# A matmul network in split precision: seven-product pairs 5, 6, 8, 10 to 18 in place of 4, 6, 8 to 18

## Chip, cores and metric

The kernel runs on one core of a Trainium2 chip. The metric is the device time in microseconds (us) of one execution; lower is better.

## What is computed

```
out1 = white_features @ w_in.T + b_in          # 512 x 5120 @ 5120 x 256
out2 = black_features @ w_in.T + b_in
x = clip(concatenate([out1, out2], axis=1), 0, 1)
x = clip(x @ w_h1.T + b_h1, 0, 1)              # 512 -> 32
x = clip(x @ w_h2.T + b_h2, 0, 1)              # 32 -> 32
y = x @ w_out.T + b_out                        # 32 -> 1
```

All inputs are float32. Nearly all work is in the first layer.

## The kernel before

The host lays weights and both feature arrays side by side as `features`, 5120 rows of 256 + 512 + 512 columns. The 5120 rows are cut into 20 *pairs* of two tiles with 128 rows each; a pair is one buffer of 128 partitions by 2560 columns (`raw`, four slots, pair p in slot p % 4). Results of the first layer gather in four PSUM banks (`x_acc`), one for each side and each half of the 256 hidden units.

TensorE multiplies float32r values, and each value is split in two: `hi` is the rounded copy (ScalarE, `high_part`, L248), `lo` is raw minus hi (VectorE, `low_part`, L321, or L351 for a whole plain pair at once). A product is taken three times: hi·hi, hi·lo and lo·hi. `hi` and `lo` share six part slots, handed out in the order of pairs: one slot for a plain pair, two for a seven-product pair (`part_slots`). `slots_free_at[p]` is the number of pairs that TensorE must have finished (`pairs_used`) before pair p may write its slots.

A *plain* pair ("P" in `KINDS`) takes 2 tiles x 4 banks x 3 = 24 matmuls of 512 columns (L454). A *seven-product* pair ("S") is a Strassen scheme over the two tiles and two halves: 7 x 3 = 21 matmuls (L507). For this VectorE first makes ten sums and differences in `sums` (L372, L375, L379, L382, L383), ScalarE writes their high parts in two halves (L294, L296), and VectorE their low part in one instruction over 2560 columns (L395, semaphore `sums_lo`). In `strassen_pair` TensorE first waits for `plain_hi`, does two products, waits for `plain_lo`, does two, waits for `sums_hi`, does five, waits for `sums_lo` and then does five with the low part of the sums' features, two with the low weights of the plain part, and five with the low part of the sums' weights.

For pairs in `by_dma` the low part of the weights isn't made on VectorE: ScalarE writes a rounded and negated copy of the weights into `lo` (`negated_weights`, L255), and GpSimd's queue adds the raw weights onto it with an accumulating DMA (L444). ScalarE writes the negated weights of pairs p + 1 and p + 2 within its block of a seven-product pair p; they wait for that pair's raw data and for `pairs_used`.

Orders. Each engine works through the pairs in turn, and every engine's program is in a fixed order. SyncE loads the tiles of pairs 0 to 3 and the two halves of pair 4 one by one, and from pair 5 on each pair by one DMA (L232), issued when VectorE has ended the plain low parts of the pair four before. Pairs 0 and 1 run by `early_tile`, 2 and 3 by `tile`, plain pairs from 5 on by `features_pair` (low weights last). Pair 4, the first seven-product pair, has extra steps for its first half: L366 makes one sum of it, and `half_hi` and `half_lo` tell of its first parts. The last pair (19) is taken bank by bank, and before each bank VectorE joins in the seven-product results (`join`, L401).

Of the kernel before, what the change touches and what calls it, by code (L numbers as in the profile page):

```python
# [8 lines left out]
ALU = mybir.AluOpType  # L9
ACT = mybir.ActivationFunctionType  # L10

P = 128
TC = 2
RAW_SLOTS = 4
# [3 lines left out]
WARM_UP_COLUMNS = 8 * (512,) + 2 * (128,)  # L18
BY_TILE = 6

# [4 lines left out]

KINDS = "PPPPSPSPSPSPSPSPSPSP"


def columns(*sizes):
# [5 lines left out]
A11, A21, B12, B11, A12, A22, B22, B21 = columns(P, P, 512, 512, P, P, 512, 512)  # L40
SC, D1, SB, D2, SA, D3, SD, D4 = columns(P, 512, P, 512, P, 512, P, 512)

PLAIN = (A11, slice(B11.start, B21.stop))
PLAIN_FEATURES = (B11, slice(B22.start, B21.stop))
PLAIN_0, PLAIN_1 = (A11, B11), slice(A12.start, B21.stop)


def build(nc, features, params, bias_rows, out):
    n_features, width = features.shape
    batch = out.shape[0]  # L50
    pairs, pair_width = n_features // (P * TC), width * TC
# [27 lines left out]
    strassen = [p for p in range(pairs) if KINDS[p] == "S"]  # L79
    first_s, last_s = strassen[0], strassen[-1]  # L80
    final = last_s + 1
    assert first_s == RAW_SLOTS and final == pairs - 1 and KINDS[last_s - 1] == "P"

    BANKS = (2, 0, 3, 1)
    part_slots, taken = [], 0
    for kind in KINDS:
# [4 lines left out]
    slots_free_at = [max([q + 1 for q in range(p) if set(part_slots[q]) & set(part_slots[p])], default=0)  # L91
                     for p in range(pairs)]
# [2 lines left out]
        return TC * KINDS[EARLY:p].count("P") + t + 1  # L95


    by_dma = [p for p in range(first_s, pairs) if KINDS[p] == "P" or p in strassen[2:]]

    def of_kind(p):  # L100
        return [q for q in by_dma if KINDS[q] == KINDS[p]]
# [1 line left out]
    def landings(p):  # L103
        return 16 * (of_kind(p).index(p) // 2 + 1)

    assert not slots_free_at[first_s]
    for kind in "PS":
        same = [p for p in by_dma if KINDS[p] == kind]
        for p, q in zip(same, same[2:]):
# [8 lines left out]
    with ExitStack() as ctx:  # L118
# [6 lines left out]
        def sem(name):  # L125
            return ctx.enter_context(nc.semaphore(name))
# [42 lines left out]
        hi_ready = sem("hi_ready")  # L169
        lo_ready = sem("lo_ready")  # L170
        half_loaded = sem("half_loaded")
        half_hi = sem("half_hi")
        half_lo = sem("half_lo")
        plain_hi = sem("plain_hi")
        plain_lo = sem("plain_lo")
        sums_hi = sem("sums_hi")
# [31 lines left out]
        def at(t, cols):  # L208
            return slice(t * width + cols.start, t * width + cols.stop)

        @block.sync
        def _(sp):
            for part in (0, 2):
                cols = FIRST_PARTS[part]
                sp.dma_start(raw[0][:, cols], pair_dram[0, :, cols]).then_inc(first_loaded[part], 16)
            for n in range(1, RAW_SLOTS * TC):
                p, t = divmod(n, TC)
                sp.dma_start(raw[p][:, at(t, ALL)], pair_dram[p, :, at(t, ALL)]).then_inc(tile_loaded[n - 1], 16)

            for p in range(RAW_SLOTS, pairs):  # L220
                s = p % RAW_SLOTS
                if p - RAW_SLOTS < EARLY:
                    sp.wait_ge(early_lo, 2 * ((p - RAW_SLOTS) * TC + 1))
                elif KINDS[p - RAW_SLOTS] == "P":
                    sp.wait_ge(lo_ready, tiles_split(p - RAW_SLOTS, TC - 1))
                else:
                    sp.wait_ge(plain_lo, 2 * strassen.index(p - RAW_SLOTS) + 2)
                if p == first_s:
                    sp.dma_start(raw[s][:, at(0, ALL)], pair_dram[p, :, at(0, ALL)]).then_inc(half_loaded, 16)
                    sp.dma_start(raw[s][:, at(1, ALL)], pair_dram[p, :, at(1, ALL)]).then_inc(pair_loaded[s], 16)  # L230
                else:
                    sp.dma_start(raw[s][:, :], pair_dram[p]).then_inc(pair_loaded[s], 16)  # L232

            sp.dma_start(par[:, :], params).then_inc(params_loaded, 16)
            sp.dma_start(h1_bias[:, :], bias_rows[0, 0:P].rearrange("(p c) -> p c", c=1)).then_inc(biases_loaded, 16)
            sp.dma_start(h2_bias[:, :], bias_rows[0, P:2 * P].rearrange("(p c) -> p c", c=1)).then_inc(biases_loaded, 16)
            sp.dma_start(y_bias[:, :], bias_rows[0, 2 * P:2 * P + quarters].rearrange("(p c) -> p c", c=1)).then_inc(biases_loaded, 16)

            sp.wait_ge(y_ready, 2)
            sp.dma_start(out_dram, y[:, :]).then_inc(y_stored, 16)  # L240
            sp.wait_ge(y_stored, 16)

        @block.scalar
        def _(act):
            act.dma_start(raw[0][:, WHITE_1], pair_dram[0, :, WHITE_1]).then_inc(first_loaded[1], 16)

            def high_part(s, r, cols, signal):
                act.activation(hi[s][:, cols], raw[r][:, cols], ACT.Copy).then_inc(signal, 1)  # L248
# [17 lines left out]

            for p in range(EARLY, pairs):
                r = p % RAW_SLOTS
                if p == first_s:
                    act.wait_ge(half_loaded, 16)  # L270
                    for cols in PLAIN_0:
                        high_part(part_slots[p][0], r, cols, half_hi)
                if p >= RAW_SLOTS:
                    act.wait_ge(pair_loaded[r], loads(p))
                if slots_free_at[p] and p not in by_dma:
                    act.wait_ge(pairs_used, slots_free_at[p])
                if KINDS[p] == "P":
                    for t in range(TC):
                        if p < RAW_SLOTS:
                            act.wait_ge(tile_loaded[p * TC + t - 1], 16)  # L280
                        high_part(part_slots[p][0], r, at(t, ALL), hi_ready)
                else:
                    plain, summed = part_slots[p]
                    made = 5 * strassen.index(p) + 1
                    if p == first_s:
                        act.activation(hi[plain][:, PLAIN_1], raw[r][:, PLAIN_1], ACT.Copy).then_inc(plain_hi, 2)
                    else:
                        for cols in PLAIN:
                            high_part(plain, r, cols, plain_hi)

                    if p != first_s:
                        negated_weights(p + 1)
                    act.wait_ge(sums_made, made + 3)
                    act.activation(hi[summed][:, 0:D2.stop], sums[:, 0:D2.stop], ACT.Copy).then_inc(sums_hi, 1)  # L294
                    act.wait_ge(sums_made, made + 5)
                    act.activation(hi[summed][:, D2.stop:D4.stop], sums[:, D2.stop:D4.stop], ACT.Copy).then_inc(sums_hi, 1)  # L296
                    if p == first_s:
                        negated_weights(p + 1)
                    elif p != last_s:
                        negated_weights(p + 2)  # L300
# [18 lines left out]
        def _(dve):  # L319
            def low_part(s, r, cols, signal, n=1):  # L320
                dve.tensor_tensor(lo[s][:, cols], raw[r][:, cols], hi[s][:, cols].bitcast(F32),  # L321
                                  ALU.subtract).then_inc(signal, n)
# [16 lines left out]
            for p in range(EARLY, pairs):  # L339
# [13 lines left out]
                else:  # L353
                    plain, summed = part_slots[p]
                    k = strassen.index(p)
                    made = 5 * k + 1
                    x = raw[r]
                    by_tile = x[:, :].rearrange("p (t n) -> p t n", t=TC)
                    apart = B22.start - B11.start
# [1 line left out]
                    b12_twice = x[:, B12].rearrange("p (u v) -> p u v", u=1).broadcast_to([P, 2, batch])  # L361
                    if k:
                        dve.wait_ge(sums_lo, k)
                    else:
                        dve.wait_ge(half_loaded, 16)
                        dve.tensor_tensor(sums[:, D1], x[:, B11], x[:, B12], ALU.add).then_inc(sums_made, 1)  # L366
                        for n, cols in enumerate(PLAIN_0):
                            dve.wait_ge(half_hi, n + 1)
                            low_part(plain, r, cols, half_lo)
                    dve.wait_ge(pair_loaded[r], loads(p))  # L370
                    by_half = sums[:, :].rearrange("p (u v) -> p u v", u=2)
                    dve.tensor_tensor(by_half[:, :, SC], x[:, A11.start:A21.stop].rearrange("p (u v) -> p u v", u=2),  # L372
                                      by_tile[:, :, A21], ALU.subtract).then_inc(sums_made, 1)
                    if k:
                        dve.tensor_tensor(by_half[:, :, D1], b11_b22, b12_twice, ALU.add).then_inc(sums_made, 1)  # L375
                    else:
                        dve.tensor_tensor(sums[:, D3], x[:, B22], x[:, B12], ALU.add).then_inc(sums_made, 1)
                    dve.wait_ge(sums_made, made + 2)
                    dve.tensor_tensor(sums[:, SB.start:D2.stop], sums[:, SC.start:D1.stop], x[:, A22.start:B22.stop],  # L379
                                      ALU.add).then_inc(sums_made, 1)  # L380
# [4 lines left out]
                    if slots_free_at[p]:  # L385
                        dve.wait_ge(pairs_used, slots_free_at[p])
                    dve.wait_ge(plain_hi, 2 * k + 2)
                    if k:
                        for cols in (PLAIN_FEATURES if p in by_dma else PLAIN):
                            low_part(plain, r, cols, plain_lo)  # L390
                    else:
                        low_part(plain, r, PLAIN_1, plain_lo, 2)
                    dve.wait_ge(sums_made, made + 5)
                    dve.wait_ge(sums_hi, 2 * k + 2)
                    dve.tensor_tensor(lo[summed][:, :], sums[:, :], hi[summed][:, :].bitcast(F32),  # L395
# [53 lines left out]
        def _(pe):  # L449
# [52 lines left out]
            def strassen_pair(p):  # L502
# [14 lines left out]
                    return end  # L517

                k = strassen.index(p)
                if first:  # L520
                    pe.wait_ge(half_hi, 2)
                pe.wait_ge(plain_hi, 2 * k + 2)
                seven(q1, hi, A11, hi, B11, plain, plain, start=first)
                seven(c11, hi, A12, hi, B21, plain, plain)
                if first:
                    pe.wait_ge(half_lo, 2)
                pe.wait_ge(plain_lo, 2 * k + 2)
                seven(q1, hi, A11, lo, B11, plain, plain)
                seven(c11, hi, A12, lo, B21, plain, plain)
# [134 lines left out]
```

## Time and profile before

| | us |
|---|---|
| three runs | 115.15, 116.93, 117.58 (median 116.93) |
| profiled execution | 115.09 |
| its span, first to last instruction | 113.3 |

| engine | busy us | share of span | instructions |
|---|---|---|---|
| TensorE matmul | 110.0 | 97% | 508 |
| TensorE weight load (beside the matmuls) | 88.5 | 78% | 508 |
| VectorE | 102.3 | 90% | 110 |
| ScalarE | 73.9 | 65% | 82 |
| GpSimd | 15.5 | 14% | 18 |

How to read it: times are from the start of the span. PE is TensorE, PEld its weight loads, DVE VectorE, ACT ScalarE, POOL GpSimd, SP SyncE; a q behind a name is its queue. A matmul of 512 columns is listed with about 0.39 us, since matmuls are pipelined; they follow each other every 0.227 us. A share of busy time is an average; what a step is worth is told by which wait ends last there.

### The profile page before, as it was taken

How to read it: one execution, taken by the hardware profiler on the slowest of the kernel's cores; microseconds unless marked ns; L12 is line 12 of the kernel's file. 1: busy time of each engine (PE TensorE's matmuls, PEld its weight loads, DVE VectorE, ACT ScalarE, POOL GpSimd, SP SyncE). 2: the span in 40 equal slices, each digit the busy share in tenths (PEclk: the TensorE clock that was granted, in tenths of full speed). 3: DMA queues.
4: the chain of work that ended last, by engine and by line, in shares of the span. 5: the costliest groups of instructions: out<-in, count | busy, mean ns of one | idle time of the engine just before them, and what ended most of it. 6: DMA issues, size and time to landing. Idle time of an engine off the chain costs nothing.

```text
span 113.3 us, 1341 instructions
## 1 busy us (share of the span) xinstructions
PE 110.0 (97%) x508; PEld 88.5 (78%) x508; DVE 102.3 (90%) x110; ACT 73.9 (65%) x82; POOL 15.5 (14%) x18
## 2 busy tenths in 40 slices
PE   7999999999999999999999999999999999999982
PEld 2488888888888888888888888888888888888851
DVE  0566899999999999999999999999999999999972
ACT  4448876499749928992994699199559919631101
POOL 0000000004123030303023030303303030000000
PEclk9999999999999999999999999999999999999999
DMA  2999999999999997999999999999999915000000
GB/s 61 411 369 410 416 425 439 414 427 423 379 353 287 308 268 222 254 351 326 350 284 319 328 286 302 312 294 281 393 325 348 160 16 81 0 0 0 0 6 1
DMA packets 8150, 30.11 MB, mean 266 GB/s; under 512 B 972, under 2 KB 4816, under 8 KB 6224
## 3 DMA queue, kind: packets, MB, share of 16 engines
q1 hardware_dynamic: 4192, 26.22, 61.2%
q0 software_dynamic: 3808, 3.67, 20.9%
q10 hardware_dynamic: 144, 0.13, 0.5%
q8 instruction: 4, 0.07, 0.2%
q14 instruction: 2, 0.02, 0.0%
HBM read 30.02 MB, written 0.00 MB: 265 GB/s over the span
## 4 chain that ended last, share of the span: by engine, by line
PE 94%; DMA 3%; DVE 1%; ACT 0%; issue 0%
PE x_acc L454 58%; PE q L507 19%; PE x_acc L507 14%; DMA raw<-features 3%; PE q L608 1%; ACT hi L248 0%; PE q L621 0%; DVE h_act L431 0%; PE q L625 0%; DVE y L437 0%; PE x_acc L625 0%; DVE h_act L434 0%
## 5 line engine op out<-in xcount | busy, mean ns | idle before, releaser
L248 ACT ACTIVATE hi<-raw 128x1280 fp32r<-128x1280 f32 (+5 forms) x45 | 43.2, 1019 | 5.3 <-DMA raw<-features 5.3
L321 DVE TENSOR_TENSOR lo<-raw,hi 128x512 fp32r<-128x512 f32 (+6 forms) x32 | 30.2, 979 | 2.7 <-ACT hi L248 2.3
L454 PE MATMUL x_acc<-lo,hi 128*128 128x512 f32 x96 | 28.0, 389 | 0.0
L454 PE MATMUL x_acc<-hi 128*128 128x512 f32 (+1 forms) x98 | 26.4, 386 | 0.2 <-ACT hi L248 0.2
L444 POOL DMA_DIRECT2D lo<-features x14 | 15.4, 1097 | 76.5 <-ACT lo L255 76.5
L454 PE MATMUL x_acc<-hi,lo 128*128 128x512 f32 x96 | 25.9, 389 | 0.0
L395 DVE TENSOR_TENSOR lo<-sums,hi 128x2560 fp32r<-128x2560 f32 x8 | 22.6, 2820 | 0.2 <-ACT hi L296 0.2
L294 ACT ACTIVATE hi<-sums 128x1280 fp32r<-128x1280 f32 x8 | 10.2, 1276 | 18.7 <-DVE sums L379 18.7
L454 PEld LDWEIGHTS x_acc<-hi 128*128 128x128 f32 x98 | 18.2, 188 | 4.1 <-DVE hi L325 0.4
L454 PEld LDWEIGHTS x_acc<-lo,hi 128*128 128x128 f32 x96 | 17.9, 188 | 3.9 <-DVE lo L321 0.2
L454 PEld LDWEIGHTS x_acc<-hi,lo 128*128 128x128 f32 x96 | 18.0, 188 | 3.7
L351 DVE TENSOR_TENSOR lo<-raw,hi 128x2048 fp32r<-128x2048 f32 x7 | 16.0, 2291 | 0.2
L507 PE MATMUL q<-lo,hi 128*128 128x512 f32 x32 | 10.2, 389 | 0.0
L507 PE MATMUL q<-hi,lo 128*128 128x512 f32 x32 | 10.2, 389 | 0.0
L296 ACT ACTIVATE hi<-sums 128x1280 fp32r<-128x1280 f32 x8 | 10.1, 1258 | 0.0
L507 PE MATMUL q<-hi 128*128 128x512 f32 x32 | 9.8, 389 | 0.0
L255 ACT ACTIVATE lo<-raw 128x512 fp32r<-128x512 f32 x14 | 8.6, 616 | 0.1
L375 DVE TENSOR_TENSOR sums<-raw 128x1024 f32<-128x1024 f32 x7 | 8.5, 1219 | 0.0
L507 PE MATMUL x_acc<-lo,hi 128*128 128x512 f32 x24 | 8.2, 389 | 0.0
L507 PE MATMUL x_acc<-hi,lo 128*128 128x512 f32 x24 | 8.2, 389 | 0.0
L507 PE MATMUL x_acc<-hi 128*128 128x512 f32 x24 | 8.0, 389 | 0.0
L507 PEld LDWEIGHTS q<-hi,lo 128*128 128x128 f32 x32 | 6.0, 188 | 1.3
(43 smaller groups left out, 68.6 us busy)
## 6 DMA issues: line engine op xcount, KB each, us to landing
raw<-features SPq DMA_DIRECT2D x15, 1280.0 KB, 8.5
raw<-features SPq DMA_DIRECT2D x9, 640.0 KB, 9.4
lo<-features POOLq DMA_DIRECT2D x14, 256.0 KB, 10.6
raw<-features SPq DMA_DIRECT2D x2, 256.0 KB, 3.5
par<-params SPq DMA_DIRECT2D x1, 131.0 KB, 8.4
raw<-features ACTq DMA_DIRECT2D x1, 128.0 KB, 3.2
h_bias<-bias_rows SPq DMA_DIRECT2D x2, 0.5 KB
y_bias<-bias_rows SPq DMA_DIRECT2D x1, 0.0 KB
```

Source lines behind the costliest of these rows:

```text
L248: act.activation(hi[s][:, cols], raw[r][:, cols], ACT.Copy).then_inc(signal, 1)
L255: act.activation(weights(lo[s]), weights(raw[r]), ACT.Copy, scale=-1.0).then_inc(weights_negated, 1)
L294: act.activation(hi[summed][:, 0:D2.stop], sums[:, 0:D2.stop], ACT.Copy).then_inc(sums_hi, 1)
L296: act.activation(hi[summed][:, D2.stop:D4.stop], sums[:, D2.stop:D4.stop], ACT.Copy).then_inc(sums_hi, 1)
L321: dve.tensor_tensor(lo[s][:, cols], raw[r][:, cols], hi[s][:, cols].bitcast(F32), ALU.subtract).then_inc(signal, n)
L351: dve.tensor_tensor(features_of(lo[s]), features_of(raw[r]), features_of(hi[s]).bitcast(F32), ALU.subtract).then_inc(lo_ready, TC)
L375: dve.tensor_tensor(by_half[:, :, D1], b11_b22, b12_twice, ALU.add).then_inc(sums_made, 1)
L395: dve.tensor_tensor(lo[summed][:, :], sums[:, :], hi[summed][:, :].bitcast(F32), ALU.subtract).then_inc(sums_lo, 1)
L444: pool.dma_start(weights(lo[part_slots[p][0]]), pair_dram[p].rearrange("p (t n) -> p t n", t=TC)[:, :, W].bitcast(F32R), accum_op=ALU.add) ...
L454: return pe.matmul(x_acc[b][:, cols], w_part[s][:, at(t, slice(half * P, (half + 1) * P))], x_part[s][:, at(t, x_cols)], start=start, stop ...
L507: return pe.matmul(bank[:, :], w_part[w_slot][:, w], x_part[x_slot][:, x], start=start, stop=stop, skip_group_check=True)
L608: last = pe.matmul(h1_acc[j * units:(j + 1) * units, 0:P], par[:, b * units:(b + 1) * units], x_act[:, b, j * quarter:(j + 1) * quarter], ...
```

## The change

The seven-product pairs are 5, 6, 8, 10, 12, 14, 16, 18; there are eight of them as before. Pair 4 becomes a plain pair taken by tiles (`tile`), still loaded in two halves. Pair 5 is the first seven-product pair, loaded whole, with none of the extra steps for a first half. Pair 6 is now in `by_dma`, and pair 5 is not. Part slots follow from `KINDS`: pair 4 has slot 4, pair 5 slots 5 and 0, pair 6 slots 1 and 2, pair 7 slot 3, pair 8 slots 4 and 5; `slots_free_at[8]` is 6 where it was 5.

```diff
-KINDS = "PPPPSPSPSPSPSPSPSPSP"
+IN_TILES = 4
+KINDS = "PPPPPSSPSPSPSPSPSPSP"
...
-    by_dma = [p for p in range(first_s, pairs) if KINDS[p] == "P" or p in strassen[2:]]
+    by_dma = [p for p in range(first_s + 1, pairs)]
...
-                if p == first_s:
+                if p == IN_TILES:
                     sp.dma_start(raw[s][:, at(0, ALL)], pair_dram[p, :, at(0, ALL)]).then_inc(half_loaded, 16)
                     sp.dma_start(raw[s][:, at(1, ALL)], pair_dram[p, :, at(1, ALL)]).then_inc(pair_loaded[s], 16)
...
-                if p == first_s:
-                    act.wait_ge(half_loaded, 16)
-                    for cols in PLAIN_0:
-                        high_part(part_slots[p][0], r, cols, half_hi)
-                if p >= RAW_SLOTS:
+                if p > IN_TILES:
                     act.wait_ge(pair_loaded[r], loads(p))
...
-                        if p < RAW_SLOTS:
+                        if p < IN_TILES:
                             act.wait_ge(tile_loaded[p * TC + t - 1], 16)
+                        elif p == IN_TILES:
+                            act.wait_ge((half_loaded, pair_loaded[r])[t], 16)
                         high_part(part_slots[p][0], r, at(t, ALL), hi_ready)
...
-                    made = 5 * strassen.index(p) + 1
-                    if p == first_s:
-                        act.activation(hi[plain][:, PLAIN_1], raw[r][:, PLAIN_1], ACT.Copy).then_inc(plain_hi, 2)
-                    else:
-                        for cols in PLAIN:
-                            high_part(plain, r, cols, plain_hi)
+                    made = 5 * strassen.index(p)
+                    for cols in PLAIN:
+                        high_part(plain, r, cols, plain_hi)
...
-                    else:
-                        dve.wait_ge(half_loaded, 16)
-                        dve.tensor_tensor(sums[:, D1], x[:, B11], x[:, B12], ALU.add).then_inc(sums_made, 1)
-                        for n, cols in enumerate(PLAIN_0):
-                            dve.wait_ge(half_hi, n + 1)
-                            low_part(plain, r, cols, half_lo)
...
-                    if k:
-                        dve.tensor_tensor(by_half[:, :, D1], b11_b22, b12_twice, ALU.add).then_inc(sums_made, 1)
-                    else:
-                        dve.tensor_tensor(sums[:, D3], x[:, B22], x[:, B12], ALU.add).then_inc(sums_made, 1)
+                    dve.tensor_tensor(by_half[:, :, D1], b11_b22, b12_twice, ALU.add).then_inc(sums_made, 1)
...
-                    if k:
-                        for cols in (PLAIN_FEATURES if p in by_dma else PLAIN):
-                            low_part(plain, r, cols, plain_lo)
-                    else:
-                        low_part(plain, r, PLAIN_1, plain_lo, 2)
+                    for cols in (PLAIN_FEATURES if p in by_dma else PLAIN):
+                        low_part(plain, r, cols, plain_lo)
...
-                if first:
-                    pe.wait_ge(half_hi, 2)
                 pe.wait_ge(plain_hi, 2 * k + 2)
                 seven(q1, hi, A11, hi, B11, plain, plain, start=first)
                 seven(c11, hi, A12, hi, B21, plain, plain)
-                if first:
-                    pe.wait_ge(half_lo, 2)
                 pe.wait_ge(plain_lo, 2 * k + 2)
```

## Rows read from the trace of the kernel before

**Rows 1.** The page: busy time, and the chain's share by engine.
```profile
PE 110.0 (97%) x508; PEld 88.5 (78%) x508; DVE 102.3 (90%) x110; ACT 73.9 (65%) x82; POOL 15.5 (14%) x18
...
PE 94%; DMA 3%; DVE 1%; ACT 0%; issue 0%
```

**Rows 2.** The chain in order of time: start us, us, what.
```profile
4.71 22.09 PE x_acc L454 x98
...
37.00 0.23 PE q L507
...
41.76 5.44 PE x_acc L454 x24
```

**Rows 3.** Timeline of DVE: start us, us, engine, line, operation.
```profile
13.24 6.23 DVE L321 TENSOR_TENSOR lo<-raw,hi 128x1280 fp32r<-128x1280 f32 x4 [0.44 <-ACT hi L248]
...
25.25 2.83 DVE L395 TENSOR_TENSOR lo<-sums,hi 128x2560 fp32r<-128x2560 f32 x1 [0.25 <-ACT hi L296]
...
30.27 0.42 DVE L372 TENSOR_TENSOR sums<-raw 128x256 f32<-128x256 f32 x1
...
33.53 2.22 DVE L321 TENSOR_TENSOR lo<-raw,hi 128x128 fp32r<-128x128 f32 x2
35.67 2.82 DVE L395 TENSOR_TENSOR lo<-sums,hi 128x2560 fp32r<-128x2560 f32 x1
38.40 2.29 DVE L351 TENSOR_TENSOR lo<-raw,hi 128x2048 fp32r<-128x2048 f32 x1
...
43.86 1.82 DVE L321 TENSOR_TENSOR lo<-raw,hi 128x512 fp32r<-128x512 f32 x2
45.60 2.82 DVE L395 TENSOR_TENSOR lo<-sums,hi 128x2560 fp32r<-128x2560 f32 x1
48.46 2.29 DVE L351 TENSOR_TENSOR lo<-raw,hi 128x2048 fp32r<-128x2048 f32 x1
```

**Rows 4.** Timeline of the weight loads (PEld) in pairs 4 and 6.
```profile
28.45 0.64 PEld L507 LDWEIGHTS q<-lo,hi 128*128 128x128 f32 x3
...
37.07 0.19 PEld L507 LDWEIGHTS q<-lo,hi 128*128 128x128 f32 x1
...
38.66 0.64 PEld L507 LDWEIGHTS q<-lo,hi 128*128 128x128 f32 x3
```

**Rows 5.** Timeline of ACT: pair 4's high parts, negated weights of pairs 8 and 10.
```profile
18.25 0.83 ACT L248 ACTIVATE hi<-raw 128x128 fp32r<-128x128 f32 x2 [0.30 <-DMA raw<-features]
19.90 1.28 ACT L286 ACTIVATE hi<-raw 128x1280 fp32r<-128x1280 f32 x1 [0.81 <-DMA raw<-features]
...
35.06 0.61 ACT L255 ACTIVATE lo<-raw 128x512 fp32r<-128x512 f32 x1
...
45.40 0.61 ACT L255 ACTIVATE lo<-raw 128x512 fp32r<-128x512 f32 x1
```

**Rows 6.** SP's issues of `raw` from 12.5 to 14 us: pair 5.
```profile
L232 SPq DMA_DIRECT2D raw<-features x1: 328/328/328, 12.8 to 12.8; - x1
...
DMA to landing us min/median/max: 11.0/11.0/11.0
```

**Rows 7.** POOL's issues: all (page), timeline, landings of 30 to 32 and 40 to 42.
```profile
lo<-features POOLq DMA_DIRECT2D x14, 256.0 KB, 10.6
...
30.82 1.09 POOL L444 DMA_DIRECT2D lo<-features  x1 [3.62 <-ACT lo L255]
...
46.31 1.09 POOL L444 DMA_DIRECT2D lo<-features  x1 [4.62 <-ACT lo L255]
...
DMA to landing us min/median/max: 8.4/8.4/8.4
...
DMA to landing us min/median/max: 13.6/13.6/13.6
```

**Rows 8.** Window view of the warm-up: PE, PEld, DVE, ACT, POOL, clock, DMA share, GB/s.
```profile
0.70:4.50 3.80, 3.73 (x10) 1.31 (x10) 0.31 (x2) 1.63 (x3) 0.00 (x0) 1.00 0.69 225
```

More of the change, by code:

```diff
@@ L44 @@
 PLAIN_FEATURES = (B11, slice(B22.start, B21.stop))
-PLAIN_0, PLAIN_1 = (A11, B11), slice(A12.start, B21.stop)
 def build(nc, features, params, bias_rows, out):
@@ L81, in build @@
     final = last_s + 1
-    assert first_s == RAW_SLOTS and final == pairs - 1 and KINDS[last_s - 1] == "P"
+    assert IN_TILES == RAW_SLOTS and first_s == IN_TILES + 1 and KINDS[IN_TILES] == "P" and KINDS[first_s + 1] == "S" and final == pairs - 1 and KINDS[last_s - 1] == "P"
     BANKS = (2, 0, 3, 1)
@@ L104, in landings @@
         return 16 * (of_kind(p).index(p) // 2 + 1)
-    assert not slots_free_at[first_s]
     for kind in "PS":
@@ L171, in build @@
         half_loaded = sem("half_loaded")
-        half_hi = sem("half_hi")
-        half_lo = sem("half_lo")
         plain_hi = sem("plain_hi")
@@ L355, in _ @@
                     k = strassen.index(p)
-                    made = 5 * k + 1
+                    made = 5 * k
                     x = raw[r]
```

## Prediction

> **What bounds the kernel now.** I read the page first. TensorE is busy for 97% of the span and is 94% of the chain that ended last [rows 1]. The chain in order of time shows how solid this is: from 4.71 to the last products it is one run of matmuls, 5.44 us for a plain pair (24 products) and 4.76 us for a seven-product pair (37.00 to 41.76, 21 products, 0.227 each) [rows 2]. So data preparation costs nothing as long as it is early enough, and the question for any change of order is how early it is. That is read by setting VectorE's timeline beside the weight loads of TensorE. The tightest place is pair 6: VectorE ends the low part of its sums (L395) at 35.67 + 2.82 = 38.49 [rows 3], and the first weight load that follows the wait on it starts at 38.66 [rows 4]. That is 0.17 us of slack.. Its round from one L351 to the next is 48.46 - 38.40 = 10.06 us [rows 3] against 5.44 + 4.76 = 10.20 of TensorE, so it gains only some 0.13 us a round: what it loses early, it hardly earns back.
>
> **What the change leaves alone.** There are eight seven-product and twelve plain pairs before and after, so TensorE's 508 matmuls stay. Only pairs 4 and 5 trade places in its order: pair 4 would run 26.80 to 32.24, pair 5 32.24 to 37.00, and pair 6 starts at 37.00 as before. Fourteen weight transfers stay too (pair 6 gets one, pair 5 loses it). All gain or loss must come from waits, and as the chain has none from 4.71 to the last product of the pairs [rows 2], no wait is there to be removed: in this execution the gain is zero at best.
>
> **Pair 4 as a plain pair.** ScalarE writes its high parts when the halves land, 18.25 and 19.90 [rows 5]: ready at 19.53 and 21.18. VectorE is free at 13.24 + 6.23 = 19.47 [rows 3] and needed 6.23 / 4, some 1.5 us, for each tile of 1280 columns: 19.6 to 21.1, 21.2 to 22.7. TensorE wants them from 26.8: hidden. What stood here before was better use of the same time: VectorE began pair 4's sums and two low parts from its first half and had pair 4 finished at 25.25 + 2.83 = 28.08 [rows 3], wanted at 28.45 [rows 4]. Now the costly work is that of pair 5.
>
> **Pair 5 as the first seven-product pair.** It arrives in one transfer, issued at 12.83 and landed 11.0 us later, at 23.8 [rows 6]. Nothing ahead of it in the queue changes. So VectorE idles from 22.7 to 23.8 and then runs the block that pair 6 has in the trace: 3.26 us from L372 to the plain low parts (30.27 to 33.53), 2.14 us for these (33.53 to 35.67, all columns, since pair 5's weights no longer come by DMA), 2.82 us for L395 [rows 3]. 23.85 + 3.26 + 2.14 + 2.82 = 32.07. TensorE wants it one seven-product pair ahead of pair 6's wait [rows 4], 38.66 - 4.76 = 33.90: 1.8 us of slack. The merged sum (L375) is within the 3.26, and takes the place of L366 and L377.
>
> **Pair 6 right behind it.** Two costly blocks now follow each other without a plain pair between. The block starts at 32.07; it lasts 3.26, then 1.74 us for the plain low parts of the features alone (43.86 to 45.60), then 2.82 [rows 3]: 39.89. TensorE wants it at 38.66 [rows 4]. With 0.05 us at each of two semaphores the first product can go at about 39.97, a **stall of 1.3 us** where before there was none. Part of it falls sooner: the plain low parts end at about 37.2 against 37.07 [rows 4], which takes 0.1 to 0.2 of the same 1.3. Bounds: if pair 5 could land at the pace of the tiles before it (two halves at 1.65 us each behind 19.90, the gap from 18.25 to 19.90 [rows 5]), it would be there at 23.2 and the stall 0.7; at the other end, instructions of VectorE overlap by 2.82 - 2.73 = 0.09 us where nothing is waited for (35.67 to 38.40 is 2.73), and if two more waits broke this, the stall were 1.5. I take 1.3, as pair 5's transfer and its queue are those of the trace.
>
> **Behind pair 6.** The buffers of pair 8 now come free when pair 5 ends (37.00), not pair 4 (31.56). ScalarE's negated weights of pair 8, at 35.06 before [rows 5], therefore wait until 37.05, and pair 7's high parts stand behind them. In the trace VectorE can start on the next plain pair 3.1 us after such a start (45.40 to 48.46); so L351 of pair 7 starts at 40.1 in place of 38.40 [rows 3], by this wait and by VectorE's own lateness alike. All of VectorE is 1.7 us later from there, TensorE 1.3. Pair 8's sums are ready at 45.60 + 2.82 + 1.7 = 50.1, wanted at 38.66 + 10.20 + 1.3 = 50.2. That just holds (cost 0, to 0.2 if not), and later rounds gain 0.13 each. The joins of the last stage start on TensorE's own signals: 0, and if VectorE's extra lateness came through there, 1.7 - 1.3 = 0.4.
>
> **Weights by DMA.** Pair 6's negated weights are written after pair 5's sums: L296 would end near 28.7, POOL issues 0.9 us after the start of L255 (45.40 to 46.31) [rows 5, 7], so at 29.6. The transfer issued at 30.82 landed in 8.4 us [rows 7]: 38.0, wanted at 38.66 + 5 x 0.227 = 39.8, or 41.1 after the stall. Hidden. The largest landing, 13.6 us (issued at 40.6) [rows 7], would give 43.2. Pair 8's is issued at 37.05 + 0.9, wanted at 41.1 + 10.2 = 51.3, so within 13.6 us it just arrives; later ones have the longer time of the trace, less some 0.8.
>
> A 256 KB transfer from POOL took 8.4 and 13.6 us here [rows 7]. The Trainium skill, "DMA: Bandwidth & Descriptors", section "Anatomy of one DMA — SWDGE (gpsimd) path", gives about 2.0 us plus bytes over 436 GB/s, so an estimate of 2.6 us; the trace disagrees. By that rule the late-weights rival below would have no chance; by the rows it keeps one. The sum is the same by both.
>
> **Sum.** 0 (products) + 0 (pair 4) + 1.3 (pair 6) + 0 (pair 8 on) = 1.3 us. The profiled execution took 115.09 us (span 113.3, 1.8 around it): 116.4. The runs of before have a median of 116.93, 1.84 above it, and spread over 2.4 us. I take that part as untouched: 116.93 + 1.3 = **118.2 us**, 1.1% longer.
>
> **Rivals.**
> A. *Weights late.* If pair 6's weights take 13.6 us, TensorE waits until 43.2 in place of 41.1: 2.1 more, in all 3.4, 120.3 us. For it: the median of the 14 landings is 10.6 us [rows 7], and at 29.6 + 10.6 = 40.2 little is left. Against: the neighbour in time, issued at 30.82, took 8.4 with as many feature transfers about.
> B. *A slower TensorE after the stall.* The ten warm-up products (4352 columns) took 3.73 us, the 1.2 GHz level though the granted clock reads 1.00 [rows 8]; the plain pairs run at 512 columns in 0.227 us, the 2.4 GHz level. If the stall put TensorE back for as long again (3.8 us), 9 products would cost 0.2 more each: 1.8, in all 3.1, 120.0 us. Against: a 1.3 us pause is short beside that start, and no pause of this length stands in the trace to show it either way. The Trainium skill, "TensorE: Matmul & The Clock Gate", section "HAM oscillation — how this bites in real kernels", says that waits between bursts of matmuls can throttle the engine again; it speaks against the change, and no row here decides it.
> C. *Hidden after all.* Pair 5 lands early, at 23.2 or sooner: stall 0.7 or less, 117.6 us or below.
> D. *The other sign.* The 1.84 us of the median over the profiled run could be pair 4's second half coming late in ordinary runs. Then before waits at its pair 4 (28.08 against 28.45, so from 0.37 us on), and after does not, as plain pair 4 has over 5 us: it would show 1.3 alone, 116.4 us, 0.5% faster. It decides from 0.37 + 1.3 = 1.7 us of lateness of that half alone. Against: a late half usually means that pair 5 is late as well, and then after loses as much.
>
> **Chances.** Forecast (stall 1.1 to 1.6, 118.0 to 118.5): 0.58. A 0.12, B 0.05, C 0.12, D 0.13. Over 2% is 2.3 us, about what a measurement of this kernel can tell from no change. A and B are beyond it (0.17), and the spread of runs puts a little of the forecast there: slower 0.22, same 0.74, faster 0.04 (part of D with that spread). Range: down to D and a fast run of the forecast, 116.0; up to A, 120.4.
>
> **What would show it.** In the profile after: a TensorE idle of about 1.3 us near 38.7 to 40 at L507, released by VectorE's L395, perhaps a first bit near 37.1 by L321; VectorE idle of about 1.1 us before an L372 at 23.8; ScalarE's L255 waiting until 37.0; 508 matmuls; pair 7 beginning at 43.1. It is wrong if pair 6's sums are done by 38.7, if a wait on weights stands on TensorE, or if products behind the stall take 0.43 us.

## Result, and the profile after

The changed kernel takes 117.34 us in the median of 14 runs (116.92 to 118.9), the kernel before 117.25 (115.15 to 120.61, 14 runs). The ratio after to before is 1.0125, 95% interval [1.0073, 1.0176]: 1.25% or some 1.4 us slower, inside the 2% that counts as the same. The medians lie nearer together than the ratio, because the ratio leaves out executions over 1.5% above the fastest of their kernel, and the kernel before had more of them.

The profiled execution of after has a span of 117.0 us, a long one: 11 of the 14 had 115.0 to 116.0. These are its page's first lines and the chain's shares, to be set against [rows 1], and then its waits (engine, line, what it waited for: us in total, times, longest). Lines are numbered anew: L488 is the old L507, L376 the old L395, L344 the old L351, L253 the old L255.

```profile
span 117.0 us, 1334 instructions
...
PE 111.4 (95%) x508; PEld 88.8 (76%) x508; DVE 102.8 (88%) x108; ACT 73.9 (63%) x81; POOL 15.5 (13%) x18
...
PE 71%; DMA 16%; ACT 5%; issue 3%; DVE 3%; DVEq 0%; ACTq 0%
```

The waits of TensorE and its weight loads in the same execution:

```profile
PEld q L488 <- DMA lo<-features: 1.9, 1, 1.9
PEld q L488 <- DVE lo L376: 1.6, 2, 1.3
PE q L488 <- DMA lo<-features: 1.4, 1, 1.4
PE q L488 <- DVE lo L376: 0.9, 1, 0.9
```

The 508 matmuls are there as before, the chain isn't TensorE's alone any more. VectorE's timeline, where pairs 5 to 8 are made (against [rows 3]):

```profile
13.27 9.42 DVE L314 TENSOR_TENSOR lo<-raw,hi 128x1280 fp32r<-128x1280 f32 x6 [0.46 <-ACT hi L246]
24.42 0.43 DVE L359 TENSOR_TENSOR sums<-raw 128x256 f32<-128x256 f32 x1 [1.74 <-DMA raw<-features]
...
29.82 2.82 DVE L376 TENSOR_TENSOR lo<-sums,hi 128x2560 fp32r<-128x2560 f32 x1
...
37.67 2.82 DVE L376 TENSOR_TENSOR lo<-sums,hi 128x2560 fp32r<-128x2560 f32 x1
40.82 2.29 DVE L344 TENSOR_TENSOR lo<-raw,hi 128x2048 fp32r<-128x2048 f32 x1 [0.33 <-ACT hi L246]
...
48.02 2.82 DVE L376 TENSOR_TENSOR lo<-sums,hi 128x2560 fp32r<-128x2560 f32 x1
50.89 2.29 DVE L344 TENSOR_TENSOR lo<-raw,hi 128x2048 fp32r<-128x2048 f32 x1
```

VectorE has pair 4 done at 22.69, idles 1.74 us until pair 5 has landed at 24.4, and runs pairs 5 and 6 back to back: pair 6's low part of the sums is ready at 37.67 + 2.82 = 40.49. ScalarE's timeline against [rows 5]:

```profile
36.30 1.26 ACT L289 ACTIVATE hi<-sums 128x1280 fp32r<-128x1280 f32 x1
37.73 0.64 ACT L253 ACTIVATE lo<-raw 128x512 fp32r<-128x512 f32 x1 [0.17 <-PE x_acc L488]
38.27 4.21 ACT L246 ACTIVATE hi<-raw 128x1280 fp32r<-128x1280 f32 x4
```

ScalarE ends L289 at 37.56 and waits until 37.73 for TensorE's use of pair 5; pair 7's high parts come behind. That is why L344 sits idle for 0.33 us before 40.82. What TensorE pays, in its weight loads (against [rows 4]):

```profile
40.54 0.53 PEld L488 LDWEIGHTS q<-lo,hi 128*128 128x128 f32 x3 [1.27 <-DVE lo L376]
...
50.89 0.53 PEld L488 LDWEIGHTS q<-lo,hi 128*128 128x128 f32 x3 [0.28 <-DVE lo L376]
```

The first, at pair 6, is 1.27 us, the second, at pair 8, 0.28. Some of that is no loss, since weight loads run ahead of the products. TensorE's timeline, at the starts of pairs 6, 7, 8 and 9, shows what the products lost:

```profile
37.47 0.39 PE L488 MATMUL q<-hi 128*128 128x512 f32 x1
...
43.40 1.07 PE L435 MATMUL x_acc<-hi 128*128 128x512 f32 x4
...
48.84 0.39 PE L488 MATMUL q<-hi 128*128 128x512 f32 x1
...
53.79 1.07 PE L435 MATMUL x_acc<-hi 128*128 128x512 f32 x4
```

Pair 6 took 5.93 us from its first product to the next pair's, pair 8 took 4.95, and each seven-product pair of before took 4.76: 1.17 + 0.19, some 1.4 us. That is of the size of the ratio. The rest of this execution's 3.7 us over before's span lies elsewhere: 0.6 us in the first products (the four of 256 columns took 1.19 us against 0.72), and 1.75 us at pair 10 (6.51 us), where TensorE waited for weights whose transfer, issued at 48.73, took 15.3 us. The chain in order of time has it:

```profile
48.73 15.31 DMA lo<-features
```

### The profile page after: what moved, and what is told of

It reads as the page before. It is cut to its first block, busy times and chain, and to the rows that moved or that the text cites. A ratio compares the mean times of both kernels' runs of the same rounds, so it can differ in the third digit from the quotient of the medians.

```text
span 117.0 us, 1334 instructions
## 1 busy us (share of the span) xinstructions
PE 111.4 (95%) x508; PEld 88.8 (76%) x508; DVE 102.8 (88%) x108; ACT 73.9 (63%) x81; POOL 15.5 (13%) x18
## 4 chain that ended last, share of the span: by engine, by line
PE 71%; DMA 16%; ACT 5%; issue 3%; DVE 3%; DVEq 0%; ACTq 0%
PE x_acc L435 47%; DMA lo<-features 13%; PE q L488 13%; PE x_acc L488 9%; DMA raw<-features 3%; ACT hi L246 2%; PE q L585 1%; ACT hi L289 1%; DVE sums L361 1%; ACT hi L287 1%; DVE sums L363 1%; ACT lo L253 1%; PE q L598 0%; DVE sums L359 0%; DVE h_act L412 0%
## 5 line engine op out<-in xcount | busy, mean ns | idle before, releaser
L246 ACT ACTIVATE hi<-raw 128x1280 fp32r<-128x1280 f32 (+5 forms) x45 | 44.5, 1045 | 9.0 <-DMA raw<-features 9.0
L435 PE MATMUL x_acc<-hi 128*128 128x512 f32 (+1 forms) x98 | 26.9, 392 | 0.2 <-ACT hi L246 0.2
L425 POOL DMA_DIRECT2D lo<-features x14 | 15.3, 1096 | 79.5 <-ACT lo L253 79.5
L376 DVE TENSOR_TENSOR lo<-sums,hi 128x2560 fp32r<-128x2560 f32 x8 | 22.5, 2818 | 0.0
L344 DVE TENSOR_TENSOR lo<-raw,hi 128x2048 fp32r<-128x2048 f32 x7 | 16.0, 2292 | 1.1 <-ACT hi L246 0.9
L488 PE MATMUL q<-hi,lo 128*128 128x512 f32 x32 | 10.3, 393 | 1.4 <-DMA lo<-features 1.4
L488 PE MATMUL q<-lo,hi 128*128 128x512 f32 x32 | 10.4, 397 | 0.9 <-DVE lo L376 0.9
L289 ACT ACTIVATE hi<-sums 128x1280 fp32r<-128x1280 f32 x8 | 10.0, 1256 | 0.0
L488 PE MATMUL q<-hi 128*128 128x512 f32 x32 | 9.9, 390 | 0.0
L361 DVE TENSOR_TENSOR sums<-raw 128x1024 f32<-128x1024 f32 x8 | 9.8, 1220 | 0.0
L253 ACT ACTIVATE lo<-raw 128x512 fp32r<-128x512 f32 x14 | 8.6, 617 | 0.6 <-DMA raw<-features 0.5
L488 PEld LDWEIGHTS q<-hi,lo 128*128 128x128 f32 x32 | 6.0, 188 | 3.1 <-DMA lo<-features 1.9
L488 PE MATMUL x_acc<-lo,hi 128*128 128x512 f32 x24 | 8.2, 390 | 0.0
L488 PE MATMUL x_acc<-hi,lo 128*128 128x512 f32 x24 | 8.2, 390 | 0.0
L488 PE MATMUL x_acc<-hi 128*128 128x512 f32 x24 | 8.0, 389 | 0.0
## 6 DMA issues: line engine op xcount, KB each, us to landing
lo<-features POOLq DMA_DIRECT2D x14, 256.0 KB, 11.6
```

The source lines that it names most:

```text
L253: act.activation(weights(lo[s]), weights(raw[r]), ACT.Copy, scale=-1.0).then_inc(weights_negated, 1)
L344: dve.tensor_tensor(features_of(lo[s]), features_of(raw[r]), features_of(hi[s]).bitcast(F32), ALU.subtract).then_inc(lo_ready, TC)
L425: pool.dma_start(weights(lo[part_slots[p][0]]), pair_dram[p].rearrange("p (t n) -> p t n", t=TC)[:, :, W].bitcast(F32R), accum_op=ALU.add) ...
L435: return pe.matmul(x_acc[b][:, cols], w_part[s][:, at(t, slice(half * P, (half + 1) * P))], x_part[s][:, at(t, x_cols)], start=start, stop ...
L488: return pe.matmul(bank[:, :], w_part[w_slot][:, w], x_part[x_slot][:, x], start=start, stop=stop, skip_group_check=True)
```

## Experiments

Two readings fit the waits at pairs 6 and 8. *V*: VectorE's costly blocks in a row are late at pair 6. *B*: pair 8's buffers come free one pair later, ScalarE waits for them ahead of pair 7's high parts, and VectorE is late at pair 8. A third, *W*: late weight transfers. Ratios are to the kernel before, run on the same chip beside each.

**The changed kernel again** (`a_again`; no edit).

> The changed kernel once more, for a profile and a ratio beside the others. Theory V (VectorE's two costly blocks in a row decide): ratio to before about 1.011 (1.3 us), TensorE idle of some 1.4 us ahead of the low parts of pair 6's sums, released by VectorE's L376. Theory W (late weight transfers decide): the idle stands on DMA lo<-features and the one at pair 6 is a small share.

Measured: 117.4 us median, ratio 1.0122 [1.0038, 1.0205]: the loss is repeated. Its profiled execution took 392 us with every product slowed (last section), so no wait is read from it.

**Less for VectorE at pair 6** (`a_half_sums`).

```diff
-                    dve.tensor_tensor(lo[summed][:, :], sums[:, :], hi[summed][:, :].bitcast(F32),
+                    part = slice(0, D2.stop if k == 1 else pair_width)
+                    dve.tensor_tensor(lo[summed][:, part], sums[:, part], hi[summed][:, part].bitcast(F32),
```

> The changed kernel, with the low part of pair 6's sums made over the first 1280 of the 2560 columns (this part of the computation is left out). VectorE's block is 1.4 us shorter there. Theory V alone: the stall at pair 6 goes, 1.3 us faster than the changed kernel, ratio to before 1.00. Theory B (ScalarE's wait for pair 8's buffers holds pair 7's high parts until 40.7, so VectorE gains nothing behind pair 6): no stall at pair 6, but one of 1.3 to 1.5 us at pair 8's low part of the sums, and the ratio stays at 1.010 to 1.012.

Measured: 117.32 us, ratio 1.0146 [1.0052, 1.0239]. The stall at the low part of pair 6's sums is gone and the time stays. Its weight loads by the timeline (L377 and L489 are the low part of the sums and the products):

```profile
39.17 0.65 PEld L489 LDWEIGHTS q<-lo,hi 128*128 128x128 f32 x3
...
50.62 0.53 PEld L489 LDWEIGHTS q<-lo,hi 128*128 128x128 f32 x3 [1.22 <-DVE lo L377]
```

And VectorE's timeline, at pair 7:

```profile
40.54 2.29 DVE L344 TENSOR_TENSOR lo<-raw,hi 128x2048 fp32r<-128x2048 f32 x1 [1.52 <-ACT hi L246]
```

The 1.3 us that VectorE was spared (1.48 in place of 2.82) became 1.52 us of waiting for ScalarE, and 1.22 us of TensorE's weight loads turned up at pair 8. V alone falls. But this trace doesn't show the buffer wait. ScalarE's timeline, at the second half of pair 6's sums and at pair 8's negated weights:

```profile
36.17 1.26 ACT L289 ACTIVATE hi<-sums 128x1280 fp32r<-128x1280 f32 x1
37.45 0.63 ACT L253 ACTIVATE lo<-raw 128x512 fp32r<-128x512 f32 x1
```

L289 ends at 37.43 and L253 starts at 37.45, with no idle time to speak of. ScalarE is late here because pair 6's sums came late from VectorE: the two costly blocks hold up pair 7's high parts through ScalarE too, until about the moment when the buffer comes free. The next runs take them apart.

**Pair 5 in two halves** (`a_two_halves`). The first-half steps that before had at pair 4, now at pair 5.

```diff
-                if p == IN_TILES:
-                    sp.dma_start(raw[s][:, at(0, ALL)], pair_dram[p, :, at(0, ALL)]).then_inc(half_loaded, 16)
+                if p in (IN_TILES, first_s):
+                    half = half_loaded if p == IN_TILES else first_s_half
+                    sp.dma_start(raw[s][:, at(0, ALL)], pair_dram[p, :, at(0, ALL)]).then_inc(half, 16)
...
+                    else:
+                        dve.wait_ge(first_s_half, 16)
+                        dve.tensor_tensor(sums[:, D1], x[:, B11], x[:, B12], ALU.add).then_inc(sums_made, 1)
+                        for n, cols in enumerate(PLAIN_0):
+                            dve.wait_ge(half_hi, n + 1)
+                            low_part(plain, r, cols, half_lo)
```

> The changed kernel with pair 5 loaded in two halves and VectorE's and ScalarE's first steps on its first half, as the kernel before had them at pair 4. VectorE idles 1.7 us before pair 5 in the profile after; I expect 0.9 to 1.0 us of it used, so pair 6's sums 0.95 earlier and the stall there 0.4. Theory V: the whole kernel 0.95 us faster than the changed one, ratio about 1.003. Theory B: the 0.95 comes back as a stall at pair 8, ratio stays at 1.010 to 1.012.

Measured: 117.59 us, ratio 1.0147 [1.0061, 1.0234]. VectorE had pair 6 ready 1.8 us earlier than in the profile after and waited it all out again. Its timeline:

```profile
35.84 2.82 DVE L400 TENSOR_TENSOR lo<-sums,hi 128x2560 fp32r<-128x2560 f32 x1
40.48 2.29 DVE L356 TENSOR_TENSOR lo<-raw,hi 128x2048 fp32r<-128x2048 f32 x1 [1.83 <-ACT hi L251]
```

ScalarE's timeline, at pair 8's negated weights:

```profile
37.40 0.63 ACT L258 ACTIVATE lo<-raw 128x512 fp32r<-128x512 f32 x1 [1.67 <-PE x_acc L512]
```

Here ScalarE is idle for 1.67 us until TensorE is through with pair 5: the buffer wait, and this time it alone.

**Both bounds down** (`a_halves_neg`). The same, and pair 8's negated weights moved.

```diff
-                    elif p != last_s:
+                    elif p not in (strassen[1], last_s):
                         negated_weights(p + 2)
...
+                    if p == strassen[2]:
+                        negated_weights(p)
                     plain, summed = part_slots[p]
```

> As a_two_halves, and pair 8's negated weights are written by ScalarE after pair 7's high parts instead of before them, so that the wait for pair 8's buffers no longer holds these. Theory B: now the gain is real, a stall of 0.4 at pair 6 and none at pair 8, ratio 1.003, while a_two_halves stays at 1.010 or more. Theory V: no different from a_two_halves. Theory W: slower, since pair 8's weights go out 1.3 us later.

Measured: 115.92 us (115.6 to 117.04, 12 runs), ratio 1.0006 [0.9963, 1.0049]. The cost of the change is gone with its order of pairs still in place; in its waits TensorE has none from the first product to the last stage.

**The wait alone, in the kernel before** (`b_wait`).

```diff
-                    act.wait_ge(pairs_used, slots_free_at[p])
+                    act.wait_ge(pairs_used, slots_free_at[p] + (p == 8))
```

> The kernel before, all in its own order, with one wait lengthened: ScalarE's negated weights of pair 8 wait until pair 5 is used (37.0) and not pair 4 (31.6), which is the wait that the change brings. Theory B (this wait alone suffices): L351 of pair 7 goes from 38.4 to 40.1 to 40.5, TensorE idles 1.2 to 1.4 us at pair 8's low part of the sums and nowhere else, ratio 1.011. Theory V (only VectorE's two blocks in a row cost): ratio 1.000.

Measured: 117.63 us, ratio 1.0113 [1.0059, 1.0168]. One semaphore value, with nothing else of the change, brings a ratio of nearly its size. ScalarE's timeline, at pair 8's negated weights:

```profile
37.79 0.63 ACT L255 ACTIVATE lo<-raw 128x512 fp32r<-128x512 f32 x1 [2.80 <-PE x_acc L454]
```

VectorE's, at pair 7:

```profile
40.88 2.29 DVE L351 TENSOR_TENSOR lo<-raw,hi 128x2048 fp32r<-128x2048 f32 x1 [2.56 <-ACT hi L248]
```

The weight loads, at pair 8:

```profile
50.96 0.53 PEld L507 LDWEIGHTS q<-lo,hi 128*128 128x128 f32 x3 [1.28 <-DVE lo L395]
```

In products, from one pair's first to the next pair's: pair 7 took 5.61 us against 5.44 in before, pair 8 5.91 against 4.76, and the last pair 5.97 against 5.58. That is 1.7 us.

**VectorE's two blocks alone** (`a_neg`). Only the second edit of `a_halves_neg`.

> The changed kernel with only the order of ScalarE changed: pair 8's negated weights after pair 7's high parts. The wait for pair 8's buffers is off the path, VectorE's two blocks in a row stay. Theory V: the stall at pair 6's low part of the sums stays (0.9 to 1.4 us by when pair 5 lands), none at pair 8, ratio 1.008 to 1.011. Theory B alone: ratio 1.000 to 1.003.

Measured: 116.75 us (115.4 to 117.01, 12 runs), ratio 1.0031 [0.999, 1.0072]. The profiled execution (117.01 us) has the stall at pair 6 in full and none at pair 8. VectorE's timeline, at the start of pair 5:

```profile
24.35 0.43 DVE L361 TENSOR_TENSOR sums<-raw 128x256 f32<-128x256 f32 x1 [1.99 <-DMA raw<-features]
```

The weight loads, at pair 6:

```profile
40.48 0.53 PEld L490 LDWEIGHTS q<-lo,hi 128*128 128x128 f32 x3 [1.25 <-DVE lo L378]
```

Pairs 5 and 6 together took 10.66 us against 2 x 4.76, so V costs this execution 1.1 us. Two other executions took 115.4 and 115.5, nine of the twelve 116.56 to 117.01. Against before the loss is only 0.3%, not apart from nothing by its interval and below the 1.008 that theory V had as its least. But that isn't the price of V, because before has a wait of its own that this kernel lacks (`b_again`). The kernel `b_dma6_more` below, run in the same session, moves the same weights by DMA and keeps before's order of pairs: its median is 115.32 us, 1.4 us under this one (no interval was taken for the two). So V costs 1.1 to 1.4 us in most executions. That the two short ones are those where pair 5 landed early is likely and not shown. V's stall hangs on when pair 5 lands, B's on TensorE's own pace. The kernel without weight transfers shows this within one trace (next but one).

With the wait for the buffer out of the way, the loss by the ratio went from 1.25% to 0.3%. Mending B alone thus gained something, mending V alone nothing.

**Half of both** (`a_halfsums_neg`): the edits of `a_half_sums` and `a_neg`.

> Both bounds of the changed kernel taken down: half of pair 6's low part of the sums (the other half is left out) and pair 8's negated weights after pair 7's high parts. By both theories together: no stall at pair 6, pair 7's high parts ready at 39.7, so VectorE 0.8 us earlier than in a_half_sums and some 0.5 us left at pair 8; ratio 1.003 to 1.006, against 1.012 with either edit missing.

Measured: 116.5 us (115.69 to 120.45, 12 runs), ratio 1.0025 [0.9986, 1.0065], a bit under the expected 1.003 to 1.006. The wait left at pair 8 is 0.6 us on the weight load and 0.16 on the product; pair 8 took 5.21 us against 4.76. The buffer is off the path here, so this rest is the way through ScalarE that `a_half_sums` showed.

**No weight transfers**, from after and from before (`a_no_wdma`, `b_no_wdma`).

```diff
-                pool.dma_start(weights(lo[part_slots[p][0]]),
-                               pair_dram[p].rearrange("p (t n) -> p t n", t=TC)[:, :, W].bitcast(F32R),
-                               accum_op=ALU.add).then_inc(weights_landed(p), 16)
...
-                pe.wait_ge(weights_landed(p), landings(p))
+                pe.wait_ge(weights_negated, by_dma.index(p) + 1)
```

> The changed kernel without the 14 accumulating weight transfers (this part of the computation is left out); TensorE waits for ScalarE's negated copy instead. Theory V: the stall at pair 6 stays, 115 to 115.5 us of span in the quiet executions, ratio about 1.009 to before, spread of the runs smaller. Theory W: the loss goes, ratio at or below 1.00.

> The kernel before without its 14 accumulating weight transfers (this part of the computation is left out). If the long executions of the kernel before (up to 120.6 us) come from late weight transfers, the spread falls to within 1 us and the ratio to before is 0.99 to 1.00; if they come from late feature loads or from VectorE's 0.17 us of slack, the spread stays. Against a_no_wdma it gives the cost of the order of pairs without any weight transfer: 1.3 us by theory V.

Measured: a_no_wdma 117.78 us, ratio 1.0171 [1.01, 1.0243]; b_no_wdma 115.45 us (115.07 to 116.08), ratio 0.9977 [0.9918, 1.0036]. The loss doesn't come from weight transfers: W falls. The quotient of the two, 1.0171 / 0.9977 = 1.019, is some 2 us and over the 1.3 us that I expected, with intervals of 0.7% and 0.6% on either side. The products of the two traces say where it goes: pair 7 took 5.60 us against 5.44, pair 8 5.93 against 4.76, the last pair 5.95 against 5.53. That is 1.75 us, where the prediction had 1.3. Without its weight transfers the kernel before also spread less: 115.07 to 116.08 in 6 runs, where before itself reached 118.68 in the same session. This is what was expected if its long executions come from late weights. In the trace of a_no_wdma pair 5 landed early (VectorE idle 0.28 us, at 22.9), so pair 6's sums were ready at 38.97, before TensorE's weight load at 39.05. V cost nothing in this execution, and B did it all. VectorE's timeline:

```profile
22.89 0.43 DVE L359 TENSOR_TENSOR sums<-raw 128x256 f32<-128x256 f32 x1 [0.28 <-DMA raw<-features]
...
36.15 2.82 DVE L376 TENSOR_TENSOR lo<-sums,hi 128x2560 fp32r<-128x2560 f32 x1
40.58 2.29 DVE L344 TENSOR_TENSOR lo<-raw,hi 128x2048 fp32r<-128x2048 f32 x1 [1.61 <-ACT hi L246]
```

The weight loads, at pairs 6 and 8:

```profile
39.05 0.64 PEld L484 LDWEIGHTS q<-lo,hi 128*128 128x128 f32 x3
...
50.66 0.53 PEld L484 LDWEIGHTS q<-lo,hi 128*128 128x128 f32 x3 [1.29 <-DVE lo L376]
```

**The kernel before again** (`b_again`; no edit).

> The kernel before run as its own rival: ratio 1.00, which shows how wide the interval of no change is. Profile as before: no TensorE idle between the first product and the last stage, or, if it falls into a longer execution, the wait that makes it longer. Theory W: such an execution waits on DMA lo<-features.

Measured: 116.34 us, ratio 0.9954 [0.9876, 1.0033]. The profiled execution took 120.35 us, and its trace has one large wait: TensorE at pair 5's low weights, for 3.27 us. The transfer was issued at 25.82 and took 12.8 us to land. In the first trace of before the same transfer took 8.2 us from 25.98 and was there at 34.2, 0.6 us ahead of its first weight load at 34.80. TensorE's timeline:

```profile
38.64 3.16 PE L454 MATMUL x_acc<-hi,lo 128*128 128x512 f32 x8 [3.27 <-DMA lo<-features]
```

These eight products take 3.16 us, where before's took 1.98. The window view of the stretch behind the wait (columns: PE, PEld, DVE, ACT, POOL busy, granted clock, DMA share, GB/s):

```profile
38.64:39.50 0.86, 0.86 (x4) 0.71 (x5) 0.86 (x1) 0.86 (x1) 0.00 (x0) 0.95 1.11 335
39.50:42.70 3.20, 3.20 (x9) 2.52 (x8) 3.17 (x4) 0.75 (x2) 0.00 (x0) 0.50 1.04 258
42.70:47.00 4.30, 4.30 (x20) 3.51 (x20) 4.27 (x6) 2.44 (x2) 1.09 (x1) 0.99 0.88 257
```

After standing still for over 3 us TensorE was granted half its clock, the 1.2 GHz level, from 39.50 to 42.70, with a product every 0.43 us. From their first to pair 6's the eight products took 2.96 us against 1.82, and pair 6 took 5.35 against 4.76. That is 1.7 us on top of the wait: this is the mechanism of rival B, in the kernel before.

**The other half of the change alone** (`b_dma6`, then `b_dma6_more` with the same code).

```diff
-    by_dma = [p for p in range(first_s, pairs) if KINDS[p] == "P" or p in strassen[2:]]
+    by_dma = [p for p in range(first_s + 2, pairs)]
...
+                    if p == strassen[1]:
+                        negated_weights(p)
...
-                    if p == first_s:
-                        negated_weights(p + 1)
-                    elif p != last_s:
+                    if p not in (first_s, last_s):
                         negated_weights(p + 2)
```

> One part of the change alone, on the kernel before: pair 6's weights' low parts come by DMA, pair 5's are made by VectorE; the order of pairs stays. VectorE's low parts of pair 5 take 2 x 1.49 in place of 2.35 us, pair 6's plain low parts 1.74 in place of 2.14: pair 6's sums 0.1 to 0.2 later, against a slack of 0.17. Theory V: ratio 1.000 to 1.002, so the change's cost lies in the order of pairs. Rival, that the moved transfer costs: 1.01.

Measured: 115.49 us, ratio 0.9992 [0.9926, 1.0057]: moving the transfer costs nothing.

> The kernel b_dma6 once more: the order of pairs of before with pair 6's weights, not pair 5's, by DMA. It may beat both kernels in the median of all runs: its quiet executions as those of before (ratio 0.997 to 1.002), and without the wait of 3.3 us on pair 5's weights that the long execution of b_again showed. I expect a median of 115.4 to 115.8 and none of its runs above 118.

Measured: 115.32 us (115.18 to 116.67, 12 runs) beside 117.17 of before (115.32 to 121.57, 29 runs over the session), ratio 0.994 [0.9905, 0.9975]. It beats both kernels by a little. Pair 5's low weights are made on VectorE here, so the wait of `b_again` can't arise. The times fit that: of the 63 executions of before in the three sessions, 15 took over 119 us with a mean granted clock of 0.97 to 0.99, as the one in `b_again` did, and of the 18 of this kernel none did (nor of the 6 of `b_no_wdma`). Only one long execution was traced, and `a_halfsums_neg`, which makes pair 5's weights on VectorE too, has one of 120.45 us. So that pair 5's weights lift the median of before is likely, not shown.

The change has two parts, then: this transfer gives back up to 0.6%, and the order of pairs costs more than the 1.25% that is left over: 1.0125 / 0.994 = 1.019 as an estimate, the 1.9% of the two kernels without transfers.

## Why the prediction held, and where a step did not

The time held: 118.2 us forecast, 117.34 measured; 1.1% forecast, 1.25% by the ratio. Part of that is luck: the order of pairs costs some 1.9%, not 1.1%, and the moved transfer, priced at 0, gives the rest back. Step by step:

- **TensorE's work, pair 4, pair 5:** as forecast. 508 matmuls; pair 4 ready at 22.7; pair 5's block 24.42 to 32.64 is 8.2 us as priced. Pair 5 landed 0.6 us later than in the trace before.
- **Pair 6 (term 1.3 us):** in the profile after, 1.27 us of stall on the weight load at the place named, released by L376, and 1.17 us of products. The step was right where pair 5 lands late (`a_neg`, 1.1 us of products). As the cause of the whole loss it was over-rated: taking it away leaves the time where it was (`a_half_sums`, `a_two_halves`).
- **"Behind pair 6" (term 0):** this is the step that failed. I had its numbers: ScalarE's L255 held to 37.05, L351 at 40.1, VectorE 1.7 us late. (The 3.1 us from the one to the other came from a row where VectorE itself was busy until 48.42, so it could have been less; it measured 3.09 in `after` and `b_wait`.) I then set them against a TensorE already 1.3 us late and wrote that pair 8 "just holds". With that stall ahead of it this is true: pair 8 lost 0.19 us in the profile after. So I priced the wait at what it adds to the other stall, and never alone. Alone it costs 1.13% (`b_wait`), and when VectorE isn't late at pair 6, weight loads wait the same 1.2 to 1.3 us at pair 8, and with pair 7 and the last pair the products lose 1.7 us. The two delays lie in parallel, of nearly one size by chance, and the sum of 1.3 was near either. An engineer who had mended VectorE's path by this prediction would have gained nothing.
- **Joins (term 0, 0.4 if VectorE's lateness came through):** in b_wait and a_no_wdma weight loads of the last stage wait 0.8 us in all on L401's or L382's joins, and the last pair's products take 0.4 us longer (5.97 against 5.58, 5.95 against 5.53). So the 0.4 is real where VectorE is late and TensorE wasn't held before it. In the profile after, 5.53, there is none of it.
- **Weights by DMA:** pair 6's transfer, forecast at 29.6 and issued at 30.13, landed in 9.8 us, at 39.9, ahead of TensorE even without a stall (39.8 and this execution's 0.6 of later start). Rival A's mechanism came in the profile after at pair 10, not 6: 15.3 us to land, 13.6 being the largest before. A wait on weights was one of the signs named for a wrong prediction, and in this execution it stands, worth 1.75 us; the loss over the runs isn't made of it (`a_no_wdma`). The rule of "DMA: Bandwidth & Descriptors" in the Trainium skill, an estimate of 2.6 us, is again far under the trace.
- **Rival B (slower TensorE):** not after this stall. Behind it the 24 products of pair 7 take 5.44 us as before. But the mechanism is real: after a wait of 3.3 us in `b_again` the granted clock was 0.50 for 3.2 us and cost 1.7 us, near the 1.8 that I had for it.
- **Rival C (hidden):** half true. Pair 5 does land early in some executions (22.9 in a_no_wdma) and the stall at pair 6 is gone there, but the time doesn't fall, as the buffer wait then takes over.
- **Rival D (the median of before holds a wait that after lacks):** not pair 4's second half, but something of the kind. The absolute median of after is level with that of before (117.34 to 117.25), and b_again shows a wait on pair 5's weights that after can't have. The trace of before had this to read: 0.6 us of slack on that transfer, which the prediction didn't price. The lowest times of the two, 115.15 and 116.92, lie 1.8 us apart. My 116.93 + 1.3 carried the 1.84 us of the median over the profiled run over whole, and after has only some of it; I put the 0.9 us by which 118.2 was too high down to that, without a run that proves it.

## What to carry to other kernels

When a stall is found on one engine's path, price every other delay of the change as if that stall weren't there: two parallel delays of the same size look like one, and mending one of them can show nothing (V here) or less than both together. In a fixed program order, a wait for a buffer is worth what is queued behind it: pair 8's weights were needed 13 us later, pair 7's high parts behind them at once, and putting the patient instruction last took most of the loss away (1.25% to 0.3%), and with pair 5 in two halves all of it. A ratio to a kernel that has a wait of its own is not the price of a mechanism: compare with a kernel that lacks this wait as well. A change of order also changes which buffers come free when, so the slot table must be read anew, not only the work.

## What the runs showed of the hardware that I had not expected

- Pair 5's landing moves between executions of the same queue: it took 10.1 us in a_no_wdma, 11.0 in before, 11.6 in after, 11.8 in a_neg, and was there between 22.9 and 24.4. In two halves (a_two_halves) the second was issued at 12.76 and landed 9.8 us later, at 22.6, earlier than any of the whole ones.
- Accumulating transfers of 256 KB, as long as features were being loaded, landed in 8.2 to 15.3 us in the traces of before and after, and in as little as 4.6 in another (a_neg, issued at 40.63).
- A wait of 0.85 us (pair 6) or 1.44 us (pair 10) in after left TensorE's granted clock at 1.00 and the next plain pairs at 5.44 and 5.45 us. The wait of 3.27 us in b_again was followed by 3.2 us at a granted clock of 0.50.
- In one execution of the changed kernel (a_again, 392 us) products of 512 columns followed each other every 0.84 us nearly throughout, with the granted clock shown as 1.00. Twenty microseconds held 26 of them (columns: PE, PEld, DVE, ACT, POOL busy, granted clock, DMA share, GB/s):

```profile
50.00:70.00 20.00, 20.00 (x26) 10.35 (x25) 0.54 (x1) 2.42 (x3) 1.22 (x1) 1.00 0.01 1
```
